# A decoder layer on one core: cross-attention's tasks laid out anew over its rounds, and feed-forward scores in units of eight heads

**Trace summary.** One profiled execution on the slowest core, in us unless ns is written; L12 is line 12 of the kernel. 1 busy time (PEld: TensorE's weight loads), 2 busy tenths in 40 slices (PEclk: granted clock), 3 DMA queues, 4 the chain that ended last, 5 costly groups with the idle time before them and its releaser, 6 DMA issues. The chain is left out here.

```text
span 4114.0 us, 95372 instructions
## 1 busy us (share of the span) xinstructions
PE 3691.4 (90%) x34364; PEld 2671.0 (65%) x34364; DVE 2596.5 (63%) x6225; ACT 1596.1 (39%) x2842; POOL 648.8 (16%) x784
## 2 busy tenths in 40 slices
PE   7999999994899989989898998899899859999998
PEld 6988999993556655655655555565565636666665
DVE  4444444444677767767777777677777756666665
ACT  3222223221344544444444444444445433332322
POOL 0000000003011111101111011111111103332222
PEclk9999999997899999999999999899999979999999
DMA  2000000003546454654646555364554520000000
GB/s 94 13 13 12 9 7 8 12 9 76 95 90 106 90 103 84 109 94 82 108 80 111 91 97 101 73 113 89 95 102 93 93 60 5 13 12 17 15 12 13
DMA packets 121819, 256.97 MB, mean 62 GB/s; under 512 B 18564, under 2 KB 99276, under 8 KB 118364
## 3 DMA queue, kind: packets, MB, share of 16 engines
q1 hardware_dynamic: 113136, 243.95, 31.5%
q10 hardware_dynamic: 8300, 7.69, 0.7%
HBM read 99.79 MB, written 9.83 MB: 27 GB/s over the span
## 5 line engine op out<-in xcount | busy, mean ns | idle before, releaser
L1391 DVE CUSTOM_DVE_ANT_0 ca_rowmax<-ca_rowmax,ca_msk 100x1024 f32<-100x1024 f32 (+1 forms) x1024 | 929.2, 921 | 383.6 <-PE ca_rowmax L1159 377.1
L1097 ACT ACTIVATE ca_prob<-ca_unit 128x800 f32<-128x800 f32 x640 | 534.6, 835 | 558.7 <-PE ca_unit L1283 558.6
L1159 PE MATMUL ca_rowmax<-ca_ks,ca_qs 96*100 96x512 bf16 (+1 forms) x1536 | 518.6, 408 | 81.0 <-DMA ca_ks<-ca_ks 47.6
L1283 PEld LDWEIGHTS ca_unit<-ca_qs,ca_ks 99*128 99x128 bf16 (+1 forms) x6144 | 356.0, 100 | 212.2 <-issue 124.8
L1002 POOL TENSOR_TENSOR ca_key_part<-ca_key_rest,ca_key_part 128x512 bf16<-128x512 f32 (+1 forms) x192 | 211.5, 1102 | 1680.3 <-ACT ca_key_part L1064 1680.3
L1246 PE MATMUL ca_acc<-ca_prob,ca_vaug 128*17 128x100 f32 x12288 | 444.6, 258 | 21.1 <-issue 20.8
L1283 PE MATMUL ca_unit<-ca_qs,ca_ks 99*128 99x100 bf16 (+1 forms) x6144 | 439.4, 212 | 24.1 <-issue 15.3
L1141 PE MATMUL ca_ring<-ca_wvT,ca_ctxT 128*128 128x256 f32 (+1 forms) x1536 | 418.2, 419 | 0.9 <-ACT ca_qs L1075 0.6
L1141 PEld LDWEIGHTS ca_ring<-ca_wvT,ca_ctxT 128*128 128x128 f32 (+1 forms) x1536 | 314.9, 207 | 79.7 <-issue 17.8
L1132 PE MATMUL ca_ring<-ca_ctxT,ca_wkT 128*128 128x512 f32 (+1 forms) x768 | 346.1, 573 | 2.3 <-ACT ca_ctxT L1048 2.3
L1159 PEld LDWEIGHTS ca_rowmax<-ca_ks,ca_qs 96*100 96x100 bf16 x1536 | 154.7, 128 | 243.8 <-issue 173.1
(11 more groups left out here) (260 smaller groups left out, 6598.3 us busy)
## 6 DMA issues: line engine op xcount, KB each, us to landing
ca_ks<-ca_key_part SPq DMA_DIRECT2D x768, 90.2 KB, 4.1
ca_ks<-ca_ks SPq DMA_DIRECT2D x64, 722.0 KB, 5.7
ca_ctx<-in_ctx SPq DMA_DIRECT2D x32, 1408.0 KB
ca_ks<-ca_ks SPq DMA_DIRECT2D x64, 361.0 KB, 8.9
ca_msk<-in_mask_BxSxS_ff SPq DMA_DIRECT2D x32, 564.1 KB
sa_w_stage<-in_L_attn_w_qkv SPq DMA_DIRECT2D x12, 512.0 KB, 5.4
sa_x_in<-in_x ACTq DMA_DIRECT2D x8, 400.0 KB
sa_x_res<-in_x SPq DMA_DIRECT2D x8, 400.0 KB
```

The source lines that it names most:

```text
L1097: act.activation(prob[:, s, :], unit[:, :, 0:QUAD * N], ACT.Exp).then_inc(bc.freed[0], 1)
L1159: last = pe.matmul(rowmax[0:N, s0:s1], qs[0:STACK, par, h, :], ks[0:STACK, par, h, s0:s1], start=True, stop=True)
L1283: return pe.matmul(unit[0:rows(t0 + k), k, j * N:(j + 1) * N], ks[:, par, h, keys(k)], qs[:, par, h, :], start=(j == 0), stop=True, skip_g ...
L1391: dve.tensor_tensor_reduce(rowmax[0:N, s0:s1], rowmax[0:N, s0:s1], msk[:, par, s0:s1], 1.0, -3.0e38, ALU.add, ALU.max, top[:, bank, h:h + ...
```

**Old kernel.**

| | us |
|---|---|
| time, median of 3 runs (lowest, highest) | 4102.89 (4095.11, 4107.13) |
| the profiled execution's own time | 4115.7 |
| its span | 4114.0 |
| PE busy | 3691.4 (90%) |
| PEld busy | 2671.0 (65%) |
| DVE busy | 2596.5 (63%) |
| ACT busy | 1596.1 (39%) |
| POOL busy | 648.8 (16%) |
| PE busy in 2000 to 2500 us, cross-attention | 452.43 of 500, mean granted clock 0.95 |
| PE busy in 3500 to 3700 us, feed-forward | 186.15 of 200, mean granted clock 0.97 |

**Reference program.**

```python
# cross-attention: H = 16 heads, D = 16
q = _w8a8_linear(x, wq, bq)          # rows of x and wq rounded to 8-bit steps
k = cond @ wk.T + bk                 # cond: (32, 1444, 256)
v = cond @ wv.T + bv
scores = einsum('bhnd,bhld->bhnl', q, k) * inv_sqrt_d + mask[:, None]
attn = softmax(scores, axis=-1)
o = einsum('bhnl,bhld->bhnd', attn, v).reshape(B, N, C)
return _w8a8_linear(o, wo, bo)

# feed-forward: H = 16 heads of 16, R = 16, F_ = 1024
x = _rmsnorm(hidden_states, ln1_w)
attn = _attention(x, Wq, Wk, Wv, Wo)            # causal, 100 x 100 per head
mod = MOD_SCALE * jnp.tanh(attn @ A)            # (..., R)
h = _rmsnorm(residual, ln2_w)
gate_pre = h @ W_in_base.T + mod * (h @ A) @ B
mlp_out = silu(gate_pre) * (h @ W_up_base.T) @ W_down.T
return residual + mlp_out
```

**Patch.** In cross-attention: the table of tasks is new; the turned maxima (`mr`) go through bank 2 of `rowmax` and not through `unit`; ScalarE and not DVE takes the values out of PSUM, without their bias, which DVE adds to the output instead; the load of the next context stands behind the placing of the key parts and not ahead of it; the last tile's exponential is one instruction. In feed-forward: a unit is eight heads in two buffers, not four in three; the scores are four matmuls on 32 rows each, into four banks, and not one on 128 rows with zeroed keys; the gate's last product goes as a split f32r operand (three copies of `A` and `B` stacked on the rows) and not as f32.

```diff
-        1: [("eo",), ("kp", 0, 0)],
-        2: [("mh", 7), ("kp", 0, 1), ("km", 0, 0)],
-        3: [("ml", 7), ("ct", 1, 0), ("ct", 1, 1), ("ex",), ("km", 0, 1)],
-        4: [("mh", 8), ("kp", 1, 0), ("ml", 8), ("ey",)],
-        5: [("mr", 1), ("mh", 9), ("kp", 1, 1), ("km", 1, 0)],
-        6: [("ml", 9), ("ct", 2, 0), ("ct", 2, 1), ("km", 1, 1), ("ez",)],
-        7: [("mh", 10), ("kp", 2, 0), ("ml", 10)],
-        8: [("mh", 11), ("kp", 2, 1), ("km", 2, 0)],
-        9: [("ml", 11), ("vp", 0), ("km", 2, 1)],
-        10: [("mh", 12), ("qq",), ("ml", 12)],
-        11: [("mr", 2), ("qx",), ("mh", 13), ("vp", 1), ("qp",)],
-        12: [("ml", 13)],
-        13: [("mh", 14), ("vp", 2), ("ml", 14), ("qs", 0)],
-        14: [("mh", 15), ("qs", 1), ("ma",)],
-        15: [("ml", 15), ("vp", 3)],
-        16: [("mh", 0), ("ml", 0)],
-        17: [("mr", 3), ("mh", 1), ("vp", 4), ("mf",)],
...
+        1: [("eo",), ("ct", 1, 0), ("ct", 1, 1), ("mh", 7), ("kp", 0, 0)],
+        2: [("ct", 2, 0), ("mh", 8)],
+        3: [("ml", 7), ("km", 0, 0), ("kp", 0, 1), ("ex",), ("ml", 8), ("kp", 1, 0)],
+        4: [("ey",), ("ct", 2, 1), ("mr", 1)],
+        5: [("km", 0, 1), ("mh", 9), ("ml", 9), ("kp", 1, 1), ("qq",), ("km", 1, 0)],
+        6: [("mh", 10), ("ml", 10), ("kp", 2, 0)],
+        7: [("km", 1, 1), ("kp", 2, 1)],
+        8: [("mh", 11), ("ml", 11), ("km", 2, 0), ("km", 2, 1), ("ez",), ("vp", 0), ("qx",), ("ma",)],
+        9: [("mh", 12), ("vp", 1)],
+        10: [("mr", 2), ("vp", 2)],
+        11: [("ml", 12), ("qp",), ("mh", 13)],
+        12: [("ml", 13), ("vp", 3), ("mh", 14), ("ml", 14)],
+        13: [("qs", 0), ("mh", 15), ("qs", 1)],
+        14: [("ml", 15), ("vp", 4)],
+        15: [("mr", 3), ("mh", 0)],
+        16: [("ml", 0), ("mh", 1)],
+        17: [("ml", 1)],
...
-    cur_order = [t for t in timeline if t[0] in ("u", "mr")]
-    top_order = [t for t in timeline if t[0] in ("mh", "ml", "eo", "ex", "ey")]
+    cur_order = [t for t in timeline if t[0] == "u"]
+    top_order = [t for t in timeline if t[0] in ("mh", "ml", "mr", "eo", "ex", "ey")]
...
                 put(1, (1, 2))
+                if more:
+                    bn.wait_full(sp, ("ct", 2, C - 1), b)
+                    sp.sem_inc(sp_passed, 1)
+                    load_ctx(b + 1)
                 repeat(1)
...
+                elif task[0] == "vp":
+                    bank = bn.bank(task)
+                    bn.wait_full(act, task, b)
...
+                        return act.activation(
+                            vaug[0:r, par, t + n0:t + n1, :, 0:DH],
+                            ring[bank][0:r, n0 * D:n1 * D].rearrange("p (t h d) -> p t h d", t=n1 - n0, h=H), ACT.Copy)
...
                     bm.wait_out(dve, task, b)
+                    chain.link(dve.tensor_tensor(o, o, bias_row[0:N, 1, :], ALU.add))
                     quantise(dve, chain, o, o_st[:, 0:1], o_st[:, 1:2], o_st[:, 2:3], x_sc[:], x_int[:])\
                         .then_inc(o_ints, 1)
```

Feed-forward:

```diff
-    UNITS = G * NQ
+    UNITS = G * C
...
-        kz = sb("kz", [P, C, HC, T])
+        kz = sb("kz", [P, C, 2, T])
-        scores = sb("scores", [N, 3, QUAD, N])
+        scores = sb("scores", [N, 2, HC, N])
...
-                        pe.matmul(ps[bank][0:N, 0:QUAD * N], qT[:, c, b * N:(b + 1) * N],
-                                  kz[:, c, h0:h0 + QUAD, b * N:(b + 1) * N], start=True, stop=True)\
-                            .then_inc(bk.filled[bank], 1)
+                        for r in range(PAIRS):
+                            quadrant = slice(32 * r, 32 * r + 32)
+                            out_v = scored[0:N, r, :].rearrange("p (h n) -> p h n", h=2)[:, :, 0:N]
+                            last = pe.matmul(out_v, qT[quadrant, c, b * N:(b + 1) * N],
+                                             kz[quadrant, c, :, b * N:(b + 1) * N], start=True, stop=True)
+                        last.then_inc(bk.filled[SCORES], 1)
...
-                        pool.tensor_tensor(shifted[:, u % 3], scores[:, u % 3],
-                                           top[:, u % 3, :].unsqueeze(2).broadcast_to([N, QUAD, N]), ALU.subtract)\
+                        pool.tensor_tensor(shifted[:, u % 2], scores[:, u % 2],
+                                           top[:, u % 2, :].unsqueeze(2).broadcast_to([N, HC, N]), ALU.subtract)\
                             .then_inc(shift_done, 1)
...
-                        pe.matmul(ps[bank][:, 0:T], b_w[:, f * P:(f + 1) * P], wT[:], start=False, stop=True)\
+                        pe.matmul(ps[bank][:, 0:T], b_s[:, f * P:(f + 1) * P], w_s[:], start=False, stop=True)\
                             .then_inc(bk.filled[bank], 1)
```

More of the change, by code:

```diff
@@ L869, in load_ctx, with stack @@
                     .then_inc(ctx_loaded, 16)
-            def stack(b, par):
+            def stack(b, par, more):
                 def put(half, parts):
@@ L904, in step @@
                 first = isinstance(b, int) and b < 2
[L905 to L910, removed]
+                stack(b, par, more)
                 if more:
@@ L1065, in do_task, with v_out @@
                         .then_inc(mid_out, 1)
+                elif task[0] == "vp":
+                    bank = bn.bank(task)
+                    bn.wait_full(act, task, b)
+                    t = 2 * task[1]
+                    def v_out(r, n0, n1):
+                        return act.activation(
+                            vaug[0:r, par, t + n0:t + n1, :, 0:DH],
+                            ring[bank][0:r, n0 * D:n1 * D].rearrange("p (t h d) -> p t h d", t=n1 - n0, h=H), ACT.Copy)
+                    if rows(t + 1) == TL:
+                        v_out(TL, 0, 2).then_inc(bn.freed[bank], 1)
+                    else:
+                        v_out(TL, 0, 1)
+                        v_out(last_rows, 1, 2).then_inc(bn.freed[bank], 1)
                 elif task[0] == "qx":
@@ L1079, in do_task @@
                     h0 = task[1] * QUAD
-                    bank = bc.bank(task)
-                    bc.wait_full(act, task, b)
+                    bm.wait_full(act, task, b)
                     act.activation(qs[STACK:FULL, par, h0:h0 + QUAD, :].rearrange("p h n -> p (h n)"),
-                                   unit[STACK:FULL, 0, :].bitcast(BF16)[:, 0:QUAD * N], ACT.Copy)\
-                        .then_inc(bc.freed[bank], 1)
+                                   rowmax[STACK:FULL, 2 * 512:3 * 512].bitcast(BF16)[:, 0:QUAD * N], ACT.Copy)\
+                        .then_inc(bm.freed[bm.bank(task)], 1)
                 elif task[0] == "ex":
@@ L1093, in do_round @@
                     return
-                t, s = 2 * (p % PER_QUAD), slice(2 * (p % 2), 2 * (p % 2) + 2)
                 bc.wait_full(act, ("u", p), b)
[L1096 to L1101, removed]
+                act.activation(prob[:, 2 * (p % 2):2 * (p % 2) + 2, :], unit[:, :, 0:QUAD * N], ACT.Exp)\
+                    .then_inc(bc.freed[0], 1)
             run_turns(act, do_task, do_round)
@@ L1163, in do_task @@
                 if kind == "mr":
-                    g, bank = task[1], bc.bank(task)
-                    bc.wait_empty(pe, task, b)
+                    g = task[1]
+                    bm.wait_empty(pe, task, b)
                     pe.wait_ge(top_done, NQ * b + g + 1)
                     for j in range(QUAD):
-                        last = pe.transpose(unit[STACK:FULL, bank, :].bitcast(BF16)[:, j * N:(j + 1) * N],
+                        last = pe.transpose(rowmax[STACK:FULL, 2 * 512:3 * 512].bitcast(BF16)[:, j * N:(j + 1) * N],
                                             top_part[:, g * QUAD + j, :], ident_b[0:N, 0:N])
-                    last.then_inc(bc.filled[bank], 1)
+                    last.then_inc(bm.filled[bm.bank(task)], 1)
                     return
@@ L1359, in do_task @@
                     dve.tensor_tensor(qry[:], qry[:], bias_row[0:N, 0, :], ALU.add).then_inc(qry_done, 1)
[L1360 to L1374, removed]
                 elif kind == "ma":
@@ L1467, in feed_forward @@
     NEG = -3.0e38
-    UNITS = G * NQ
[L1469 to L1475, removed]
-        if step < UNITS:
[L1477 to L1484, removed]
-    AHEAD = 2
-    ring = {t: n % RING for n, t in enumerate(order)}
-    all_tiles = order + [("o", b) for b in range(G)]
+    UNITS = G * C
+    PAIRS = HC // 2
+    WIDE = 256
+    RS = 2 * 32 + R
+    assert T <= 512 and HC * DH == P and PAIRS == 4 and N <= WIDE and R <= 32
+    before = [("xt", c) for c in range(C)] + [("ht", c) for c in range(C)]
+    before += [("k", c) for c in range(C)] + [("q", c) for c in range(C)] + [("v", n) for n in range(G // 2)]
+    during = []
+    for step in range(UNITS + 3):
+        if step < UNITS:
+            during += [("up", step)]
+        if 0 <= step - 2 < UNITS:
+            during += [("pt", step - 2, half) for half in range(2)]
+    after = [("at", c) for c in range(C)] + [("ua",), ("ta",)] + [("gate", f) for f in range(FC)]
```

(133 more changed lines are left out.)

118 lines of the change are left out of this document (64 added, 54 removed), and 7 rows, old and new, of the table slots.

**Effect.** Faster: a run takes 2.8% less time than it did.

The changed kernel takes 3979.35 us (median of 4 runs, 3973.11 to 3994.81), the kernel before 4099.0 us beside it: ratio 0.9715, 95% interval 0.9677 to 0.9754. It is faster by 120 us, where 244 us were forecast and 134 us was the least that the range allowed.

The account below looks back on a forecast made before the run. TensorE was taken to bound the kernel in both changed stages. From 4103 us, 195 (cross-attention), 44 (gate's last product) and 10 (scores and units) were subtracted, giving 3854 us; predicted 3855 us, range 3765 to 3965 us.

Parts of the forecast that it names:

- TensorE bounds the kernel where the change acts: Both changed stages: TensorE sets the time; in cross-attention it is busy nine tenths, losing the rest to waits and lower clock.
- The maxima's transposes and the query transposes no longer wait: Cross-attention: a bank of `rowmax` and queries rounded three rounds earlier remove waits of 64.2 and 43.7 us.
- The wait for the stacked keys: Cross-attention: 47.6 us before next batch's first row maxima, cut by placing ahead of context load and one more value projection.
- The halved clock behind the gap: Cross-attention: after the DMA's gap the clock halves, losing some 3.7 us a time, 24 times, or 89 us.
- Cross-attention saves 195 us: Cross-attention: four fifths of 155 us of waits and 89 us of halved clock are saved, 195 us.
- Key pieces close to one another: Cross-attention: key projections wait about 1.4 us each on two ring banks, costing 270 us, about 4140 us; chance of slower 0.06.
- The gate's product in one pass: Feed-forward: the gate's last product goes from two f32 passes to one, 55.6 to about 12 us, saving 44 us.
- Units of eight heads save 10 us: Feed-forward: scores on TensorE, 100.7 us, fall to a third, but POOL sets the units' pace, so 10 us is counted.

**Why the prediction was wrong: it took a chain of DMAs for something that the new order shortens.**

The direction was right and the size half. The main cause: in cross-attention the next batch's first row maxima still wait for a chain of DMAs that begins with the last key piece, places the key parts and stacks them. The chain took 23.4 us before and 23.5 us after (medians of the batches that wait), and TensorE reached the wait 21.2 us after that piece both times. The wait went from 47.6 to 68.0 us, and the mean granted clock of 1000 to 3000 us from 0.94 to 0.92. With the stacking of eight heads cut to one the changed kernel took 3827.91 us, 151 us less, at a clock of 0.98; the same cut took 100 us from the kernel before. So by this cut, which also takes DMA traffic away, the chain and the lower clock behind it cost 52 us more after the change than before, where the forecast had 109 us of them gone.

- **TensorE bounds the kernel where the change acts, and what it loses goes to waits and to a lower clock behind them.** Right: PE was busy for 91% of the span, and the cut stacking raised the clock and lowered the time together.
- **The maxima's transposes and the query transposes no longer wait: 64.2 and 43.7 us.** Right as far as the waits go: both are gone from the trace. But 1.9 us of them a batch had stood inside the time that covers the chain of DMAs, as the next step tells.
- **The wait for the stacked keys, 47.6 us, falls, since the placing goes ahead of the context's load and one more value projection stands before it.** This is the step that failed. With the load put back ahead of the placing the kernel took 3973.65 us and the wait was 66.0 us, as with it behind. The added projection did not lengthen the cover. The placing begins only when all six key pieces are there; the last piece moved one round earlier, and so did the first maxima. Of the 21.2 us between them TensorE had stood idle for 1.9 us before, in one wait of the maxima's transposes and in that of the query transposes (0.58 and 1.30 us in one batch). The change removes these waits, and the projection's 1.7 us took their place. The prediction counted the same 1.9 us twice, as waits saved and as cover gained. This is read from the traces; what is shown by a run is that cover was lacking. With the first maxima one round later the wait was 27.1 us and the time 3920.38 us, 59 us less.
- **The halved clock behind the gap, 89 us, goes with it.** It did not, since the gap stayed: the time at 1.2 GHz behind a wait was 5.2 us a batch on average before and 9.5 us after. The 89 us took one batch's stretch of 7.4 us for all 24; with the average it is an estimated 62 us (24 x 5.2 / 2). The Trainium skill, "TensorE: Matmul & The Clock Gate", section "HAM oscillation — how this bites in real kernels", describes a loop in which each DMA wait between bursts of matmuls drops the clock to half and the next burst runs slow. The trace agrees that the clock falls behind such waits, 0.50 after a gap of 3.04 us and 0.55 after one of 2.06 us; the waits in the Trainium skill's example are longer, some 3 to 5 us.
- **Cross-attention saves 195 us.** It saved 73 us: the changed cross-attention with the old feed-forward took 4020.62 us, beside 4093.71 us. The sum counted four fifths of 155 us of waits and 89 us of clock; the stacked keys and the clock were 109 us of the 195 (0.8 x 136.6). Without them 86 us were left, and the wait grew by 20 us; that the difference, 66 us, lies near the 73 us measured may be chance, since no run separates these parts.
- **Key pieces close to one another cost 270 us by waiting on their two banks (the way to a slower kernel).** This did not happen: the waits of the key products for DVE came to 2.4 us in the whole span. Nor does this sum come out as 4140 us: with 270 us more and the 71 us for the clock (0.8 x 89) not saved, 3854 us becomes 4195 us.
- **The gate's product in one pass saves 44 us.** Right: the gate's stretch of a group fell from 16.3 to 10.5 us, 47 us over 8 groups.
- **Units of eight heads save 10 us.** They saved nothing that the traces show: the softmax's stretch of a group is 36.8 us before and after. The scores' time on TensorE fell to about a third, as forecast, but from 113.7 to 41.1 us (the 100.7 us left out part of the first group), and this was off the path. POOL took 1.52 us for 800 values, so 24.4 us for the 16 passes of a group; the rest is taken to be the round trip from a probability through TensorE and DVE back to POOL, now with two buffers, which is argued and not shown. PE's wait for the probabilities went from 20.2 to 51.2 us, and the clock of feed-forward from 0.94 to 0.90. Feed-forward saved 41 to 47 us, with 54 forecast. This part rests on the traces; no run took the units alone.

**What to carry to other kernels.**

A wait that ends with a DMA is measured from the event that starts the DMAs: set the chain's length beside the work that the other engine has from that event on. A table that moves both ends alike changes nothing, and a wait that is removed between the two ends shortens the cover by as much: idle time there must not be counted both as saved and as cover. A gap in front of TensorE can cost more than itself: a median gap of 2.2 us was followed by 9.5 us at half clock on average, an estimated loss of some 4.7 us, and one more round of cover was worth 59 us where the wait that it shortened fell by 41 us.

**What the hardware showed that was not expected.**

- Behind a 3.04 us gap TensorE ran for 13.3 us at 1.2 GHz although its rows show it busy for 13.29 us of them. On average it was 9.5 us a batch; before, with a value projection in the round behind the first maxima, it was 5.2 us. With one projection moved back there it was 8.0 us, and the clock rose from 0.92 to 0.93 while the wait grew by 16 us.
- Four score matmuls of 32 rows each (eight records) took 0.60 us for eight heads, where two of 128 rows with zeroed keys took 1.58 us. The Trainium skill, "TensorE: Matmul & The Clock Gate", section "Part 3: Packing small matmuls — row/col tiling", says that matmuls on distinct row groups run at the same time. The trace agrees: the eight records overlap within 0.60 us, at a mean of 393 ns each.
- POOL took 1523 ns for 100x800 values and 855 ns for 100x400, so doubling the width cost 1.78 times.
